# Pieces, tables, queues and orders rearranged in a two-sequence mixer and FFN kernel

**Trace summary.** How to read it: one execution, slowest core, us unless ns; L and a number is a source line. 1 busy time by engine, 2 the same in 40 slices (tenths; PEclk the granted TensorE clock), 3 DMA queues, 4 the chain that set the end, 5 groups by cost and what they waited for, 6 DMA issues and landing times.

```text
span 197.5 us, 2902 instructions; the slowest of 8 cores (194.6 to 197.5 us)
## 1 busy us (share of the span) xinstructions
PE 165.7 (84%) x994; PEld 134.9 (68%) x994; DVE 135.9 (69%) x277; ACT 100.4 (51%) x167; POOL 80.9 (41%) x82
## 2 busy tenths in 40 slices
PE   4638299978980699999894299999999999999994
PEld 2226077746850598889683299888778878888883
DVE  1597797699999875979899884898566533033321
ACT  0339586799299982779700593558441333032100
POOL 6490300398039994029999120460005039300000
PEclk9955858999997558999999579999999999999999
DMA  4979221000437344000462360000000000001004
GB/s 113 225 185 291 2 4 1 0 0 5 63 56 195 59 132 165 0 5 0 73 143 80 80 213 3 0 0 3 0 2 2 3 0 0 0 16 40 0 0 159
DMA packets 25167, 11.45 MB, mean 58 GB/s; under 512 B 17536, under 2 KB 24128, under 8 KB 25152
## 3 DMA queue, kind: packets, MB, share of 16 engines
q1 hardware_dynamic: 25152, 11.26, 23.8%
HBM read 6.53 MB, written 1.05 MB: 38 GB/s over the span
## 4 chain that ended last, share of the span: by engine, by line
PE 68%; DVE 14%; issue 6%; DMA 5%; SPq 2%; POOL 2%; ACT 2%; DVEq 0%; POOLq 0%
PE ps_a L1467 5%; PE ps_t L1395 4%; PE ps_t L1445 4%; PE ps_o L1445 4%; DVE uz L1040 3%; PE ps_a L1316 3%; PE ps_a L1320 3%; PE ps_a L1317 3%; PE ps_a L1395 2%; PE ps_t L1316 2%; PE ps_t L1317 2%; DVE rows L969 2%; PE ps_t L1320 2%; DMA TFK<-tf_all 2%; DMA rows<-x 2%
## 5 line engine op out<-in xcount | busy, mean ns | idle before, releaser
L528 POOL TENSOR_TENSOR uz<-yw,uz 128x512 f32<-128x512 f32 x8 | 11.7, 1470 | 29.1 <-DVE yw L994 29.1
L620 ACT ACTIVATE hk<-sf,b1s,w 128x512 f32<-128x512 f32 x16 | 12.8, 812 | 6.2 <-DVE unit_sum L1160 6.1
L1131 DVE TENSOR_TENSOR tf_all<-X,tf_all 128x512 f32<-128x512 f32 (+3 forms) x16 | 15.5, 1028 | 0.0
L1316 PE MATMUL ps_a<-xrh,w_hi 128*128 128x512 f32 x32 | 13.7, 428 | 0.7 <-ACT xrh L643 0.7
L1160 DVE SCALAR_TENSOR_TENSOR unit_sum<-hk,w,unit_sum 128x512 f32<-128x512 f32 x15 | 13.2, 877 | 1.0 <-ACT hk L620 0.9
L1317 PE MATMUL ps_a<-xrh,w_lo 128*128 128x512 f32 x32 | 13.1, 410 | 0.0
L1316 PE MATMUL ps_k<-xrh,w_hi 128*128 128x512 f32 x18 | 8.3, 461 | 4.0 <-DVE w_lo L925 4.0
L1467 PE MATMUL ps_a<-wd,uz 128*128 128x256 f32 x50 | 11.6, 379 | 0.0
L764 ACT ACTIVATE gs<-res 128x256 f32<-128x256 f32 x8 | 3.3, 408 | 16.0 <-DVE res L1138 13.0
L1320 PE MATMUL ps_a<-xrl,w_hi 128*128 128x512 f32 x32 | 10.5, 410 | 0.0
L1316 PE MATMUL ps_t<-xrh,w_hi 128*128 128x512 f32 x22 | 9.7, 441 | 0.8 <-ACT xrh L643 0.8
(11 more groups left out here) (265 smaller groups left out, 480.1 us busy)
## 6 DMA issues: line engine op xcount, KB each, us to landing
rows<-wgu_t SPq DMA_DIRECT2D x1, 1408.0 KB, 7.7
rows<-x SPq DMA_DIRECT2D x4, 256.0 KB, 4.9
TFK<-wi_t SPq DMA_DIRECT2D x1, 1024.0 KB, 8.9
SFK<-SF SPq DMA_DIRECT2D x16, 64.0 KB, 2.3
TFK<-tf_all SPq DMA_DIRECT2D x4, 256.0 KB, 4.0
rows<-x SPq DMA_DIRECT2D x2, 512.0 KB, 4.4
wd<-wd_t SPq DMA_DIRECT2D x1, 768.0 KB
TFK<-tf_all SPq DMA_DIRECT2D x4, 192.0 KB, 3.1
```

The costliest lines, as they stand in the source:

```text
L528: pool_tt(zs[b][:, :, at], yw[:, w % 2], zs[b][:, :, at], ALU.mult).then_inc(ev["yg_done"][b], 1)
L620: act(hk[:, r % 2], sf[:], ACT.Relu, bias=b1s[:, r:r + 1], scale=w1[:, r:r + 1]).then_inc(ev["unit_ready"], 1)
L1131: ins = tt(TF[j][:, i].rearrange("p i w s -> p w i s"), X[:, i, :, first:W].rearrange("p w (i s) -> p w i s", s=SLOT), TF[j][:, 1].rearran ...
L1316: mm(ps[:], w_hi[:, k, at], xrh[:, k], start=(k == 0), stop=False)
```

**Timings so far.**

| what | value |
|---|---|
| time, median of 3 runs | 198.96 us (198.63 to 199.02) |
| the profiled execution | 199.32 us, span 197.5 us on the slowest core |
| TensorE (PE) busy | 165.7 us (84%) |
| VectorE (DVE) busy | 135.9 us (69%) |
| ScalarE (ACT) busy | 100.4 us (51%) |
| GpSimd (POOL) busy | 80.9 us (41%) |
| chain that ended last | PE 68%, DVE 14%, issue 6%, DMA 5% |

**Task.**

```python
xn = _layernorm(x)
zxbcdt = _rmsnorm(xn, norm1_w) @ in_proj_w.T          # z, xBC (u, B, C), dt
xBC = silu(conv_b + sum(xp[:, k:k + l] * conv_w[:, k] for k in range(4)))
Bm, Cm = Bm / norm(Bm), Cm / norm(Cm)
dt = softplus(dt_raw + dt_bias)
def step(carry, inp):                                  # 8 heads, 64 wide, 16 states
    S = 1 / (1 + dt**2 * A)
    w = S * (w - dt * A * ys + dt * B * u)
    ys = ys + dt * w
    return (w, ys), einsum('bhdn,bn->bhd', ys, C)
h = xn + ((ys + D * u) * silu(z)) @ out_proj_w.T
y = h + (silu(rms(h) @ gate_w.T) * (rms(h) @ up_w.T)) @ down_w.T
g = einsum('btmh,mh->btm', relu(s[..., None] * W1 + b1), W2) + b2   # s = xn @ Win + bin
out = x + y + g @ Wout + bout
```

**Change tried.** The lists of all engines and the bank table are reordered, and these parts are changed:

- Sequence 0's row statistics, scales and normed rows go in two halves of two tiles. The clearing of `SFK` goes in four pieces, one ahead of the scales and three behind the normed rows.
- The normed rows of a sequence are written over its `x` tile, and the layer norm for the residual is made from them by ScalarE (`res = xr * ratio`) in place of GpSimd's.
- Both `x` loads are issued ahead of the weights; the rest of `wi` comes ahead of the small loads, the unit tables ahead of the last loads with a semaphore of their own.
- A projection is two calls: four matmuls against `xrh`, then two against `xrl`, with other projections between.
- The source envelope is multiplied by `bdt` before the waves are ready. The products for the state are made by themselves, later.
- `split_gate_up` goes in eight pieces of 352 columns.
- Of sequence 0's source transfers, half are issued from ScalarE's queue; the order of the output transfers is 0, 3, 2, 1 in place of 3, 2, 1, 0 for sequence 0 and 0, 3, 2, 1 for sequence 1.
- Sequence 0's `dt + bias` and its absolute value are one ScalarE operation.
- The tables of ScalarE's functions are loaded in another order.

```diff
+        def half_scales(half):
+            eng.wait_ge(ev["var_ready"][0], 2 * half + 1)
+            tiles = slice(NT // 2 * half, NT // 2 * (half + 1))
+            pool_tt(rr[0][:, tiles], row_var[0][:, tiles], neg_half[:, tiles], ALU.pow).then_inc(ev["ln_ready"][0], 1)
-            def layer_norm(b):
-                chain(pool_tt(rstd[b][:], rr[b], ratio[b], ALU.mult))
-                for t in range(NT):
-                    ins = nc.gpsimd.tensor_scalar(res[b][:, t], xt[b][:, t], mv[b][:, t, 0:1], rstd[b][:, t:t + 1], ...
-            def clear_features():
-                nc.gpsimd.memset(SFK[:], 0.0).then_inc(ev["sfk_clear"], 1)
+            def clear_sources(i):
+                nc.gpsimd.memset(SFK[:, 2 * i:2 * (i + 1)], 0.0).then_inc(ev["sfk_clear"], 1)
...
+            def source_envelopes(b):
+                wait_drained(eng, "Bs", b)
+                eng.wait_ge(ev["es_done"][b], 1)
+                pool_tt(SF[:, :, 0]..., bdt..., SF[:, :, 1]..., ALU.mult).then_inc(ev["env_done"][b], 1)
+            def source_features(b):
+                eng.wait_ge(ev["env_done"][b], 1)
+                eng.wait_ge(ev["trig_done"][b], 1)
+                for i, wave in ((1, sn), (0, cn)):
+                    ins = pool_tt(SF[:, :, i]..., SF[:, :, 0]..., wave..., ALU.mult)
...
-            def split_gate_up(k):
-                pool_tt(w_lo[:, k, 0:WG], wgu_raw[:, k], w_hi[:, k, 0:WG].bitcast(F32), ALU.subtract)
+            def split_gate_up(k, part):
+                at = slice(WG // 4 * part, WG // 4 * (part + 1))
+                pool_tt(w_lo[:, k, at], wgu_raw[:, k, at], w_hi[:, k, at].bitcast(F32), ALU.subtract)
...
# GpSimd's list, first sequence and gates
-            layer_norm_scales(0)
-            clear_features()
+            clear_outputs()
+            clear_sources(3)
+            half_scales(0)
+            half_scales(1)
+            row_ratios()
+            clear_sources(2)
+            clear_sources(0)
+            clear_sources(1)
             layer_norm_scales(1)
...
+            gate(0, 0)
+            split_gate_up(0, 2)
+            split_gate_up(0, 1)
+            source_envelopes(1)
             source_features(1)
-            gate(0, 0)
             gate(0, 1)
-            state_sources(1)
             gate(0, 2)
             gate(0, 3)
-            split_gate_up(0)
-            split_gate_up(1)
+            split_gate_up(0, 0)
+            source_products(1)
+            state_sources(1)
+            split_gate_up(1, 1)
...
# ScalarE
+            def layer_norm(b):
+                for t in range(NT):
+                    ins = act(res[b][:, t], xr[b][:, t], ACT.Copy, scale=ratio[b][:, t:t + 1])
+            def first_sources_by_head():
+                eng.wait_ge(ev["sf_ready"][0], 1)
+                for j in range(NJ):
+                    eng.dma_start(SFK[feature_rows(j, 1), ...], SF[:, j, 1]).then_inc(ev["tf_in"][0], 16)
# loads and transfers
             load_x(0)
+            load_x(1)
             load(head_loads, ev["load_head"])
-            load_x(1)
+            load(rest_loads, ev["load_rest"])
             load(small_loads, ev["load_small"])
...
+            outputs_by_head(0, 0)
             outputs_by_head(0, 3)
             outputs_by_head(0, 2)
             outputs_by_head(0, 1)
-            outputs_by_head(0, 0)
# VectorE
-            row_statistics(0)
-            normed_rows(0)
+            half_statistics(0)
+            half_statistics(1)
+            normed_half(0)
+            normed_half(1)
...
             row_statistics(1)
+            low_weights(REST)
             step_inputs(0)
-            low_weights(REST)
             steps(0)
...
             time_features(1, 0)
-            window(0, 3)
             time_features(1, 1)
             time_features(1, 2)
-            scale_features(0)
             time_features(1, 3)
+            window(0, 3)
+            convolution(1, "u0", "u1")
             hidden(0, 0)
# TensorE
-            project(0, "BC")
-            project(0, "dt")
-            project(0, "u2")
+            project_high(0, "BC")
+            project_low(0, "BC")
+            project_high(0, "dt")
+            project_low(0, "dt")
+            project_high(0, "u0")
+            project_high(0, "u1")
+            project_high(0, "u2")
...
+            project_low(0, "u1")
```

More of the change, by code:

```diff
@@ L165, in program @@
         hss, hms, hr = (small(n, NT) for n in ("hss", "hms", "hr"))
-        ln_var, rstd = (small(n, NT) for n in ("ln_var", "rstd"))
+        ln_var = small("ln_var", NT)
         xrh = sb("xrh", [P, KC, T], F32R)
@@ L375, in sources_by_head @@
                 for j in range(NJ):
-                    for c in range(2):
+                    for c in range(1 if b == 0 else 2):
                         eng.dma_start(SFK[feature_rows(j, c), :, :, SLOT * j:SLOT * (j + 1)],
@@ L788, in last_gate @@
                 act(gs[0:M, FULL % 2], ps[M:P, :], ACT.Silu).then_inc(ev["gs_last"][b], 1)
+            def first_sources_by_head():
+                eng.wait_ge(ev["sfk_clear"], H // 2 + 1)
+                eng.wait_ge(ev["sf_ready"][0], 1)
+                for j in range(NJ):
+                    eng.dma_start(SFK[feature_rows(j, 1), :, :, SLOT * j:SLOT * (j + 1)],
+                                  SF[:, j, 1]).then_inc(ev["tf_in"][0], 16)
             high_parts(HEAD)
@@ L796, in _ @@
             constants()
+            tap(0, "BC")
             high_parts(REST)
+            step_sizes(0)
+            spreader()
+            softplus(0)
+            layer_norm(0)
+            logarithms(0)
+            table("tanh")
+            tanh(0)
             features(0)
-            softplus(0)
-            tap(0, "BC")
-            logarithms(0)
+            arctan(0)
+            table("log")
+            source_exponentials(0)
             table("silu")
-            tanh(0)
             silu_bc(0)
-            table("trig")
-            arctan(0)
+            gate_input(0, 0)
             squares(0)
[L808 to L811, removed]
-            token_squares(0)
             high_bc(0)
             tap(0, "u0")
+            token_squares(0)
+            tap(0, "u1")
+            gate_input(0, 3)
             gate_input(0, 2)
+            read_input(0)
             tap(0, "u2")
-            tap(0, "u3")
-            trig(0)
-            gate_input(0, 3)
-            read_input(0)
+            gate_input(0, 1)
             inputs(1, 0)
             inputs(1, 1)
+            trig(0)
+            tap(0, "u3")
+            silu_z(0)
             table("log")
             exponentials(0)
-            gate_input(1, 3)
-            tap(1, "u2")
+            tap(1, "BC")
+            layer_norm(1)
+            first_sources_by_head()
             softplus(1)
-            tap(1, "BC")
-            tap(1, "u3")
             state_exponentials(0)
@@ L848, in _ @@
             table("trig")
             arctan(1)
+            gate_input(1, 3)
+            source_by_step(0, 0)
+            squares(1)
+            high_bc(1)
+            tokens(0, 0)
+            gate_input(1, 1)
+            scale_gate_up(0)
+            token_squares(1)
+            tap(1, "u1")
+            tokens(0, 1)
+            gate_input(1, 2)
+            tap(1, "u0")
             read_input(1)
+            source_by_step(0, 1)
+            trig(1)
+            gate_up_high_parts(0)
@@ L878, in _ @@
+            hidden_squares(0, 0)
+            hidden_squares(0, 1)
+            tokens(1, 0)
+            source_by_step(1, 0)
+            normed_hidden(0, 0)
+            unit(0)
+            tokens(1, 1)
+            unit(1)
+            source_by_step(1, 1)
+            normed_hidden(0, 1)
+            unit(2)
+            tokens(1, 2)
+            gates(0, 0)
+            unit(3)
             unit(4)
-            normed_hidden(0, 1)
             unit(5)
-            gates(0, 0)
-            source_by_step(1, 2)
+            gates(0, 2)
@@ L944, in scale_features, with statistics_of @@
                 drains(tt(sf[rows], sf[rows], ps[rows, :], ALU.mult), "ratio", b)
-            def row_statistics(b):
-                for t in range(NT):
+            def statistics_of(b, tiles):
+                for t in range(tiles.start, tiles.stop):
                     if t % 2 == 0:
@@ L952, in row_statistics, with half_statistics, normed_half @@
                 wait_alone(eng, chain.s, chain.n)
-                for t in range(NT):
+                for t in range(tiles.start, tiles.stop):
                     ins = vec.bn_aggr(mv[b][:, t], stats[:, t])
                 chain(ins)
-                ts(row_var[b][:, 0:NT], mv[b][:, :, 1], 1.0 + EPS_RMS, EPS_RMS * EPS_LN, ALU.mult, ALU.add).then_inc(ev["var_ready"][b], 1)
-                chain(ts(ln_var[b][:], mv[b][:, :, 1], EPS_LN, None, ALU.add))
-                chain(vec.reciprocal(ln_var[b][:], ln_var[b][:]))
-                tt(row_var[b][:, NT:2 * NT], row_var[b][:, 0:NT], ln_var[b][:], ALU.mult).then_inc(ev["var_ready"][b], 1)
```

(219 more changed lines are left out.)

288 lines of the change are left out of this document (135 added, 153 removed), and 34 rows, old and new, of the table BANK_JOBS.

**Predicted.** Feeding chains bound the kernel up to about 112 us, TensorE itself after; gains of 2.5 + 2.5 + 1 + 3.5 = 9.5 us take 198.96 to about 189.5 us, range 183 to 196.5 us.

**Effect.** Change in run time: -6.1%.

The changed kernel takes 186.41 us (median of 6 runs, 185.82 to 187.9) against 198.93 us for the kernel before; the ratio is 0.9394, with a 95% interval of 0.9349 to 0.9439. That is 12.5 us gained, where 9.5 us were forecast. The profiled execution has a span of 186.1 us on its slowest core, against 197.5 us.

The account below looks back on a forecast made before the run.

Parts of the forecast that it names:

- The start: Ahead of sequence 0's first kernel matmul: gains of 2.5 us, 2.5 us and 1 us from rows, low weights and output transfers.
- the normed rows: VectorE's four rows at the start: some 3.3 us go with clearing moved behind, counted 2.5 us as identity and weights land later.
- the low weights: TensorE's 3.98 us wait for VectorE's low weights, now ahead of the step inputs: 2.5 us of it counted as gain.
- the transfers: Before the first kernel matmul, six output transfers stay behind the last feature in place of eight: 1 us gained.
- The features: VectorE's time features around 100 us: TensorE's 6.25 us gap shrinks, transfers after the features stay; 3.5 us, not 7.5.
- The reason given for the features: Short pieces of GpSimd's gate split let VectorE in between, and half of them come elsewhere; part of the 3.5 us.
- The convolution: A convolution leaves the way to the time features around 100 us; part of the 3.5 us, no size of its own.
- The way to the other side: Window 3 of sequence 0 behind sequence 1's time features: TensorE's 6.25 us gap doubles, about 202 us; slower had chance 0.07.
- The last 85 us: The end of the kernel: it keeps its matmuls and gains nothing.

**Why the prediction was right in its direction and short by 3 us.**

The main cause lies between TensorE's first output projection of sequence 0 and its first kernel matmul of sequence 1 (the first of the masked-kernel products). This stretch took 16.4 us before and takes 8.7 us, as medians over the eight cores. In it VectorE's time features of sequence 1, the products that go by DMA to these kernel matmuls, stood beside GpSimd's two long pieces of the gate split, and TensorE stood idle for 6.25 us for work queued behind the features on VectorE and ScalarE. The second part is the way to the first kernel matmul of sequence 0, reached at 60.1 us in place of 65.9 us. Between the two, the windows of sequence 0 take 29.6 us in place of 31.3 us, and behind them 0.5 us go again. The slowest core, which sets the time, has less of the second part, 4.0 us.

- **The start, counted as 2.5 us for the normed rows, 2.5 us for the low weights and 1 us for the transfers: over-counted for the slowest core.** There 4.0 us came, on the median core 5.8 us. The rows did what was said of them: GpSimd's clearing beside them had blocked VectorE (4.66 us, and 1.37 us without it), and moving the clearing alone took the old kernel to 0.9848 of its time, with the first projection 4.1 us earlier on the median core. In the change the identity cost more than was counted: with the weights behind all of `x`, TensorE waited 4.07 us for it, and the first projection started only 1.5 us earlier (1.6 us on the median core), not 2.5. The wait for the low weights fell from 3.98 to 2.07 us, 1.9 us of the 2.5 counted. The 1 us for the transfers can't be read by itself: GpSimd, which waits for the same transfers, went on at 61.81 us, and the first kernel matmul started at 62.85 us, behind a bank that ScalarE drained. So most of the median core's gain, 4.1 us, lies between the first projection and the first kernel matmul (50.6 us, now 46.5 us), and no run says how it divides.
- **The features, counted as 3.5 us: the step that was mis-sized.** It said that TensorE's 6.25 us gap shrinks, but that the transfers behind the features stay, and so took half of the 7.5 us that the features had lost. On the slowest core 16.4 us became 9.8 us between the output projection and sequence 1's kernel: 6.6 us. The transfers did stay, but they run while TensorE does its two output projections, which cover them; the gap closed whole.
- **The reason given for the features was only half of it.** Short pieces do let VectorE in between: put into the old kernel alone they brought four of the features from 9.68 to 5.16 us and the kernel to 0.9828 of its time. But in the new kernel they are hardly needed. With two long pieces at the new places it took 0.9408 of the old time, against 0.9394 with eight short ones. There the features run beside none of the split, whatever its length.
- **The convolution, which was to leave the way to these features,** is worth nothing there: with it put back, 122.3 us were left behind the first kernel matmul, against 122.2 us. Ahead of that matmul it may be worth something (48.0 against 46.5 us from the first projection on).
- **The way to the other side** was that window 3 of sequence 0, put behind all time features on VectorE, holds back its gate and makes TensorE's gap double. Moved alone in the old kernel, it gained (0.9875), though TensorE waited 2.40 us for its gate. In the new kernel that wait is 0.37 us, since the features are done 1.65 us behind the start of the first output projection, and 4.35 us behind it in the old kernel with window 3 moved.
- **What the prediction did not see** is what these edits leave over. The clearing, the pieces and window 3's place together, in the old kernel, left 127.2 us behind the first kernel matmul; the new order has 5.0 us less, 4.7 us of them between the output projection and sequence 1's kernel (13.4 us, now 8.7 us). With the three edits the second output projection waited 2.40 us for window 3's gate and then took 5.41 us at a granted clock of 0.68; in the change it waits 0.37 us and takes 3.72 us. Another 1.0 us is TensorE's state increments, which now stand behind the kernel matmuls. The gate comes in time because the eight features take 4.39 us in place of 5.81 us and start 1.3 us earlier against the projection. They stand beside one gate of GpSimd's, where the old order had its state sources there too. These are readings of the timelines: no run moved GpSimd's state sources or TensorE's order alone, so how the 4.7 us divide stays open.
- **Nor did it see the early place of sequence 1's angles on VectorE,** which start at 68.76 us in place of 79.55 us. With the angles alone put back into the new kernel, the windows of sequence 0 took 37.5 us in place of 29.6 us and 129.9 us were left behind the first kernel matmul (on four cores). TensorE waited 2.93 us for VectorE and 2.84 us for ScalarE in their middle, so the new windows rest on the early angles. But the stretch behind the windows kept its 8.7 us, so the 4.7 us are not theirs.
- **The last 85 us "gain nothing"**: right. From the first kernel matmul of sequence 1 to the end it was 82.9 us, and it is 83.4 us.

That the sum came within 3 us is in part luck: on the slowest core the start was counted 2.0 us too high and the features 3.1 us too low, and the 1.4 us of the windows was not counted.

The Trainium skill's page "SBUF — State Buffer", section "Who interferes with whom", says that VectorE and GpSimd share a pair of ports, that one of them holds it for a whole instruction, and that a VectorE operation with two SBUF inputs contends with a GpSimd one that reads SBUF; `tensor_scalar`, which makes the normed rows, can contend in its two-port mode. The traces agree, though no row shows the mode of the rows: the rows took 4.66 us beside the clearing and 1.37 us without it; four features, which have two such inputs, took 9.68 us beside two long splits and 5.16 us beside eight short ones. The same section of the Trainium skill has it that an operation with two SBUF inputs does not contend with a GpSimd operation that only writes. This, too, agrees: the low parts of the head weights, two operations with two inputs, took 0.74 us beside the clearing in the new kernel and 0.74 us with no GpSimd work beside them in the old one with the clearing moved.

**What to carry to other kernels.**

When an operation takes several times as long as its like elsewhere in the same trace, look at what the neighbour engine does in that interval; moving the neighbour's work away in the order did nearly as much here as cutting it up (3.1 and 4.0 us of the rest of the span), and the two did not add. What is gained ahead of a stretch that waits for transfers is not halved by them if another engine has work that covers the transfers: look at what that engine has in its list for the interval before discounting. Measure a start and the rest of the span apart, stretch by stretch and on all cores; it shows which edits add up, and whether an edit that costs much when it is taken back acts where the gain was made.

**What the runs showed of the hardware.**

- What the start puts between the cores of one execution reaches the end. In the change, the first kernel matmul came between 58.48 and 62.85 us on the eight cores, and the rest of the span was 121.5 to 123.3 us on all of them; the core with the latest one was the slowest (186.1 us, the fastest 180.0 us). The first row transposes, which wait for the identity's transfer, started between 9.62 and 11.61 us, 2.0 us of these 4.4 us. The way from the first projection to the first kernel matmul differs too, 45.9 to 48.8 us; why stays open.
- The clock rose earlier in the change. The `u` projections before ran their first matmuls at 0.63 us each, from 24.88 to about 30.8 us, after TensorE had been idle for 3.98 us; the granted clock was 0.50, the lower of its two levels (1.2 and 2.4 GHz). In the change, after 2.07 us of idle time, they took 0.40 us each from 21.67 us on, at a granted clock of 1.00 to 30 us. From 30 to 40 us it is the other way, 0.68 as a mean against 0.96 before, so what the clock gave on balance is not shown.
